# Moving picks, shared experts and score batches in a fused vision block with 16 experts

## What was changed

Scores run three batches ahead in place of two (AHEAD). The steps of half A's choice are redistributed over the batches: the lists give the steps after each of the 8 batches of groups 2 and 3, and the four steps among the last key tiles are taken out. TensorE runs ten matmuls on the zeroed tile gm before the first real one. In the last block TensorE waits before the shared expert's group 2 until 24 steps of half B are done; the last two gate and up products of the shared expert's group 3 are issued after the turning of the indices, and its down product inside expert 0's turn. The id copies of half A move ahead of half B's steps. The scatter of each half waits for its own half, and the last expert's second half is accumulated in another bank.

```diff
-PICKS_2 = [0, 0, 2, 2, 2, 2, 2, 4]
-PICKS_3 = [2, 2, 2, 2, 2, 2, 6, 6]
-PICKS_RING = 4
+PICKS_2 = [0, 0, 1, 1, 1, 1, 8, 8]
+PICKS_3 = [0, 0, 1, 1, 1, 1, 9, 9]
+WARM = 10
+PACE = 24
-AHEAD = 2
+AHEAD = 3
...
                 sp.wait_ge(s_id, 1)
+                sp.wait_ge(s_tok1, 1)
                 sp.dma_start(gm[:, 0:E], gateT[0:DM, :]).then_inc(s_watt, 16)
...
+                pe.wait_ge(s_id, 1)
+                for n in range(WARM):
+                    pe.matmul(B[7][:, 0:128], gm[:, :], gm[:, :], start=True, stop=True)
                 tok1(0)
...
-                        if g == NG - 1 and k >= NQK - PICKS_RING:
-                            first_picks.steps(1)
...
+            def result(e, u, h):
+                if h == 1 and isinstance(e, int) and e == E - 1:
+                    return B[4][0:HC, 0:D]
+                return B[6 + u][0:HC, h * 256:h * 256 + D]
...
                 for g in range(1, NG):
+                    if g == 2:
+                        pe.wait_ge(s_top, PACE)
                     gate_up_sh(g, 0)
                     down_sh(g - 1)
-                    gate_up_sh(g, 1)
-                    gate_up_sh(g, 2)
-                down_sh(NG - 1)
-                pe.wait_ge(s_sda, NG * NT)
-
+                    if g < NG - 1:
+                        gate_up_sh(g, 1)
+                        gate_up_sh(g, 2)
+
+                pe.wait_ge(s_sda, (NG - 1) * NT)
                 pe.wait_ge(s_pick, 4)
...
                 ins.then_inc(s_topT, 1)
+                gate_up_sh(NG - 1, 1)
+                gate_up_sh(NG - 1, 2)
+                pe.wait_ge(s_sga, NG * KS)
                 pe.wait_ge(s_idx, 2)
...
+                    if e < 2:
+                        pe.wait_ge(s_sda, NG * NT)
...
+                        if h == 0:
+                            ins.then_inc(s_y0, 1)
                     ins.then_inc(s_y, 1)
...
                     gate_up(e, u, 0)
-                    if not isinstance(e, int) or e > 0:
+                    if e == 0:
+                        down_sh(NG - 1)
+                    else:
                         down(*((i, 0) if u else (i - 1, 1)))
...
                     output_sh(g - 1)
-                    item(g, 1)
-                    item(g, 2)
-                output_sh(NG - 1)
+                    if g < NG - 1:
+                        item(g, 1)
+                        item(g, 2)
                 act.wait_ge(s_top, ROUNDS // TURNS_B * (2 * TURNS_B + 1))
...
+                item(NG - 1, 1)
+                item(NG - 1, 2)
...
                     silu(e, u, 0)
+                    if isinstance(e, int) and e == 0:
+                        output_sh(NG - 1)
                     silu(e, u, 1)
...
                 def scatter(e):
-                    pool.wait_ge(s_ys, 2 * e + 2)
                     wait(pool, s_scat, e * 32)
                     for h in range(2):
+                        pool.wait_ge(s_ys, 2 * e + h + 1)
...
-                for e in range(2):
-                    gather(e)
+                gather(0)
+                product(NG - 1, 1)
+                product(NG - 1, 2)
+                gather(1)
+                gather(2)
                 residual(NG - 1)
...
+                ids(idA, topiA, TURNS_A)
+                dve.wait_ge(s_sc, NG + 1)
+                dve.wait_ge(s_stB, 2)
+                Pick(dve, statesB, stateB[:, :], topsB, topiB, s_top).steps(picks(TURNS_B))
+
                 rev = slice(None, None, -1)
                 ids(idB, topiB, TURNS_B)
-                ids(idA, topiA, TURNS_A)
...
-                    dve.wait_ge(s_y, e + 1)
+                    last = isinstance(e, int) and e == E - 1
+                    dve.wait_ge(s_y0 if last else s_y, e + 1)
...
+                        if last and h == 1:
+                            dve.wait_ge(s_y, e + 1)
-                        dve.tensor_scalar(ys[u][:, h, :], B[6 + u][0:HC, h * 256:h * 256 + D],
+                        dve.tensor_scalar(ys[u][:, h, :], result(e, u, h),
```

More of the change, by code:

```diff
@@ L1131, in vit_moe_kernel @@
             s_wdl = sem("s_wdl")
+            s_y0 = sem("s_y0")
             s_y = sem("s_y")
@@ L1216, in _ @@
                 for g in range(1, NG):
+                    if g == 2:
+                        pe.wait_ge(s_top, PACE)
                     gate_up_sh(g, 0)
                     down_sh(g - 1)
-                    gate_up_sh(g, 1)
-                    gate_up_sh(g, 2)
-                down_sh(NG - 1)
-                pe.wait_ge(s_sda, NG * NT)
+                    if g < NG - 1:
+                        gate_up_sh(g, 1)
+                        gate_up_sh(g, 2)
+                pe.wait_ge(s_sda, (NG - 1) * NT)
                 pe.wait_ge(s_pick, 4)
                 for h in range(2):
-                    ins = pe.transpose(B[5][0:HC, h * E:(h + 1) * E], topf[:, h * HC:(h + 1) * HC], ident[0:E, 0:E])
+                    ins = pe.transpose(B[7][0:HC, 256 + h * E:256 + (h + 1) * E], topf[:, h * HC:(h + 1) * HC],
+                                       ident[0:E, 0:E])
                 ins.then_inc(s_topT, 1)
@@ L1229, in _ @@
                 for h in range(2):
-                    ins = pe.transpose(B[4][0:HC, h * E:(h + 1) * E], tops[:, h * HC:(h + 1) * HC], ident[0:E, 0:E])
+                    ins = pe.transpose(B[6][0:HC, 448 + h * E:448 + (h + 1) * E], tops[:, h * HC:(h + 1) * HC],
+                                       ident[0:E, 0:E])
                 ins.then_inc(s_topT, 1)
+                gate_up_sh(NG - 1, 1)
+                gate_up_sh(NG - 1, 2)
+                pe.wait_ge(s_sga, NG * KS)
                 pe.wait_ge(s_idx, 2)
@@ L1272, in down @@
                                 pe.wait_ge(s_act, e * ITEMS + ITEMS)
-                            ins = pe.matmul(B[6 + u][0:HC, h * 256:h * 256 + D], a[:, k, h * HC:(h + 1) * HC],
+                            ins = pe.matmul(result(e, u, h), a[:, k, h * HC:(h + 1) * HC],
                                             w[:, k, :], start=(n == 0), stop=(n == len(parts) - 1))
+                        if h == 0:
+                            ins.then_inc(s_y0, 1)
                     ins.then_inc(s_y, 1)
@@ L1440, in _ @@
                     residual(g - 1)
-                    product(g, 1)
-                    product(g, 2)
+                    if g < NG - 1:
+                        product(g, 1)
+                        product(g, 2)
                 pool.wait_ge(s_idx, 1)
@@ L1460, in _ @@
                 pool.wait_ge(s_x3out, 16 * NT * NG)
-                for e in range(2):
-                    gather(e)
+                gather(0)
[3 more added lines that the diff above has]
+                gather(2)
                 residual(NG - 1)
-                for e in range(2, XAHEAD):
+                for e in range(3, XAHEAD):
                     gather(e)
@@ L1479, in _ @@
                 first_picks.steps(picks(TURNS_A) - first_picks.n)
-                dve.wait_ge(s_sc, NG + 1)
-                dve.wait_ge(s_stB, 2)
-                Pick(dve, statesB, stateB[:, :], topsB, topiB, s_top).steps(picks(TURNS_B))
                 def ids(o, topi, turns):
@@ L1505, in _ @@
                 dve.wait_ge(s_topT, 1)
-                dve.tensor_copy(idx[:, :, :], B[5][0:HC, 0:2 * E].rearrange("p (h e) -> p h e", h=2)).then_inc(s_idx, 1)
+                dve.tensor_copy(idx[:, :, :], B[7][0:HC, 256:256 + 2 * E].rearrange("p (h e) -> p h e", h=2)).then_inc(s_idx, 1)
                 dve.wait_ge(s_topT, 2)
-                dve.tensor_copy(scr[:, :, :], B[4][0:HC, 0:2 * E].rearrange("p (h e) -> p h e", h=2)).then_inc(s_idx, 1)
+                dve.tensor_copy(scr[:, :, :], B[6][0:HC, 448:448 + 2 * E].rearrange("p (h e) -> p h e", h=2)).then_inc(s_idx, 1)
                 dve.wait_ge(s_idx, 2)
```

## The program it belongs to

```python
h = relu(relu(tokens @ W1 + b1) @ W2 + b2)              # 768 -> 768 -> 192
qkv = layernorm(h) @ W_qkv + b_qkv                      # 8 heads of 192
attn = softmax(q @ k.T) / sqrt(192)                     # 36 tokens per image
h = h + (attn @ v) @ W_proj + b_proj
x = layernorm(h)
scores = sigmoid(x @ gate_weight.T)
topk_score, topk_ids = top_k(scores.T, 144)             # per expert
xg = x[topk_ids]
out = (silu(xg @ Wg) * (xg @ Wu)) @ Wd * topk_score
y = zeros.at[topk_ids].add(out)
shared = silu(x @ Ws_g.T) * (x @ Ws_u.T) @ Ws_d.T
h = h + y + shared
```

## Where the time went without the edit

| what | before |
|---|---|
| median time (3 runs, 592.02 to 593.84) | 593.32 us |
| profiled execution: its own time, and its span | 591.94 us, 590.1 us |
| mean granted TensorE clock | 0.962 |
| TensorE busy (matmul) | 522.3 us (89%) |
| VectorE busy | 315.1 us (53%) |
| ScalarE, GpSimd busy | 239.6 us, 219.5 us |
| granted clock, 340 to 345 us | 0.50 |
| granted clock, 372 to 380 us | 0.50 |
| first matmul starts at | 7.66 us |
| first half-B pick, last half-B pick ends | 379.68 us, 413.04 us |
| first matmul of expert 0 | 422.96 us |
| last matmul ends, span ends | 578.29 us, 590.1 us |

### Profiler output for the unedited kernel

One profiled execution on the slowest core, in us unless ns is written; L12 is line 12 of the kernel. 1 busy time (PEld: TensorE's weight loads), 2 busy tenths in 40 slices (PEclk: granted clock), 3 DMA queues, 4 the chain that ended last, 5 costly groups with the idle time before them and its releaser, 6 DMA issues. The chain is left out here.

```text
span 590.1 us, 11885 instructions
## 1 busy us (share of the span) xinstructions
PE 522.3 (89%) x4491; PEld 499.9 (85%) x4491; DVE 315.1 (53%) x731; ACT 239.6 (41%) x502; POOL 219.5 (37%) x226
## 2 busy tenths in 40 slices
PE   4998989989789979998997799598499999999991
PEld 4997979879789879988996799498399999999991
DVE  3153232464631662267837776799266565666650
ACT  4462322208564855574556253543232313232220
POOL 1214040405462035204510243765554646453232
PEclk9999999999999999999999879599699999999997
DMA  8714140158232003200320000921158899988830
GB/s 310 230 61 159 70 158 5 53 225 207 67 62 61 17 1 62 60 16 0 60 60 15 1 0 0 267 78 32 38 152 229 191 225 204 207 223 204 209 57 10
DMA packets 29023, 63.20 MB, mean 107 GB/s; under 512 B 4468, under 2 KB 18484, under 8 KB 28980
## 3 DMA queue, kind: packets, MB, share of 16 engines
q1 hardware_dynamic: 24376, 59.10, 35.8%
q0 software_dynamic: 4608, 3.55, 5.0%
HBM read 52.02 MB, written 10.62 MB: 106 GB/s over the span
## 5 line engine op out<-in xcount | busy, mean ns | idle before, releaser
L1256 PE MATMUL bank<-xgm,wgm 128*128 128x144 f32 x384 | 81.5, 294 | 1.3 <-ACT xgm L1365 0.5
L1257 PE MATMUL bank<-xgr,wgr 128*128 128x144 f32 x384 | 79.2, 288 | 0.0
L1457 POOL DMA_INDIRECT out<-ys,idx x32 | 48.5, 1517 | 73.7 <-DVE ys L1535 68.8
L939 POOL TENSOR_TENSOR pr<-pr,ri 72x288 f32<-72x288 f32 x32 | 21.2, 664 | 122.2 <-DVE ri L1012 121.8
L1370 ACT ACTIVATE sl<-bank 128x288 f32<-128x288 f32 x48 | 19.7, 410 | 106.3 <-PE bank L1257 106.2
L1256 PEld LDWEIGHTS bank<-xgm,wgm 128*128 128x128 f32 x384 | 60.2, 192 | 2.3 <-issue 1.4
L1257 PEld LDWEIGHTS bank<-xgr,wgr 128*128 128x128 f32 x384 | 60.8, 192 | 0.0
L779 PE MATMUL bank<-pt,vp 72*128 72x72 f32 x256 | 48.8, 287 | 7.6 <-ACT os L899 7.4
L432 PE MATMUL bank<-xh,w1h 128*128 128x288 f32 x144 | 44.5, 309 | 7.7 <-DVE w1l L555 7.7
L1273 PE MATMUL bank<-wdh,ah 128*72 128x192 f32 x192 | 49.8, 259 | 0.7 <-DVE al L1526 0.7
L1518 DVE TENSOR_TENSOR act<-bank,sl 128x288 f32<-128x288 f32 x48 | 22.0, 458 | 51.4 <-ACT sl L1370 51.4
(11 more groups left out here) (213 smaller groups left out, 1586.5 us busy)
## 6 DMA issues: line engine op xcount, KB each, us to landing
wgm<-in_Wgu SPq DMA_DIRECT2D x16, 768.0 KB, 6.1
wd<-in_Wd SPq DMA_DIRECT2D x16, 576.0 KB, 9.0
v_scratch<-vtok SPq DMA_DIRECT2D x9, 768.0 KB, 3.3
vp<-v_scratch SPq DMA_DIRECT2D x8, 864.0 KB
wgr<-in_Wgu SPq DMA_DIRECT2D x16, 384.0 KB, 8.2
xraw<-in_xT SPq DMA_DIRECT2D x3, 864.0 KB, 6.0
vtok<-in_W SPq DMA_DIRECT2D x6, 384.0 KB, 6.7
x3Tm<-in_Wqp SPq DMA_DIRECT2D x6, 384.0 KB, 4.7
```

The costliest lines, as they stand in the source:

```text
L939: pool.tensor_tensor(pr[:, b % 4, :, :], pr[:, b % 4, :, :], ri[:, b % 4, :].unsqueeze(2).broadcast_to([PAIR, BP, PAIR]), ALU.mult).then_i ...
L1256: pe.matmul(o, wgm[u][:, f:f + 128], xgm[u][:, :], start=True, stop=False)
L1257: ins = pe.matmul(o, wgr[u][:, f:f + 128], xgr[u][:, :], start=False, stop=True)
L1457: pool.indirect_dma_start(out_rows, bass.IndirectOffsetOnAxis(ap=idx[:, h, e:e + 1], axis=0), ys[e % 2][:, h, :], None, compute_op=ALU.add ...
```

## Measured

The edit cost 2.1% of the run time.

The changed kernel takes 607.0 us (median of 4 runs, 606.45 to 610.14). The kernel before, timed beside it, takes 593.58 us. The ratio is 1.021, with a 95% interval of 1.012 to 1.030, so it is slower beyond the noise, though the loss may be a little under 2%. The profiled execution took 606.45 us, with a span of 604.6 us. The span grew by 14.5 us, and the mean granted clock fell from 0.962 to 0.940.

The account below looks back on a forecast made before the run. TensorE was taken to bound most of the kernel (522 us busy of 590), VectorE the part around the change. Gains of 6.5 + 1.9 + 3 + 1.3 + 1.8 = 14.5 us gave 579 us, range 573 to 586.

Parts of the forecast that it names:

- The third batch of scores: Attention: a third batch of scores fills part of TensorE's 5.4 us wait for normalised probabilities, gaining 3 us.
- The clock behind the waits: Fourth group's attention: slow clock after TensorE's waits (0.50 from 340 to 345 us), counted within the 6.5 us gain.
- Fewer picks between the batches: Fourth group's attention: one choice step or none per batch removes stalls and the slow clock after them, 6.5 us.
- No picks among the key tiles: Key tiles: without choice steps there, TensorE's 2.8 us wait for km falls to 0.9 us, saving 1.9 us.
- The warmed start: Kernel start: the warmed clock saves 1.3 us, limited by the weights' low parts.
- The last scatter: Kernel end: the first half is scaled and scattered while the second is still multiplied, saving 1.8 us.
- The last block up to there: Between attention and final scatter: earlier flattening and ids against the moved down product and pacing wait, counted as zero.
- The rival: End of attention: late picks overrun, delay both closings and idle TensorE, pacing delays indices; about 597 us, chance of slower 0.04.

## Review

### Why the prediction was wrong

The forecast was 579 us (573 to 586), faster by 14.5 us; the kernel took 607.0 us, against 593.6 us before. Main cause of the outcome: running the scores three batches ahead, which costs 21.4 us inside the changed kernel (607.0 us, against 585.6 us with two). It was forecast to gain 3 us. That is the step that failed.

- **The third batch of scores (forecast: 3 us gained).** The sum read TensorE's wait for the normalised probabilities, 5.4 us in all, as what the lead would fill, and that wait did fall, to 1.8 us. What was left out is ScalarE's order. Its exponentials run ahead by the same constant, each can only start when VectorE has centred its batch (one per 2.0 us), and the first copy of turned probabilities and the first output are written behind them. So in the first three groups these came 1.8 to 2.0 us later, TensorE waited 1.8 us for the output (2.0 us for the copy in group 0), and in every group a wait of 1.2 us arose in the step where the lead had used up the scores. With the exponentials alone put back to two ahead, ten runs of the kernel had a median of 593.5 us, and seven of them took 588.2 to 594.5 us. With those put back and five unread matmuls in the second wait it took 582.3 us.
- **The clock behind the waits (in the sum only for what it gave back).** In group 1 TensorE's waits in the attention grew from 2.6 to 4.3 us, but the group lengthened by 4.7 us. After each of the two long waits the granted clock fell to 0.50, and matmuls started at the slow pace for some 3.3 us each time. With ScalarE's late order left as it was and twelve unread matmuls per group in the two waits, the clock stayed at 1.00 in three of four groups and the kernel took 591.2 us, 15.8 us less than the changed one: about three quarters of the 21.4 us. The forecast knew the fall in group 3 but did not ask whether the new order would make such falls in the others.
- **Fewer picks between the batches (forecast: 6.5 us in group 3).** The mechanism was right and the size nearly so, and both were hidden by the third batch: with scores two ahead group 3 takes 36.55 us instead of 42.35, 5.8 us less. With three ahead it takes 41.20 us, against 49.05 us in the kernel before with three ahead, so against the kernel before as it was (42.35 us) only 1.15 us are seen. The forecast took off 1.3 us for two query tiles that the last group lacks, but with two ahead it is no shorter than the group before it (36.54 us): it has a 0.77 us wait for the low parts of the last outputs that the others don't show. The 20 picks behind the last sums fit with 4.6 us to spare, and with two ahead, where they are 19, with 0.8 us.
- **No picks among the key tiles (forecast: 1.9 us).** TensorE's wait for the last key tiles (km) fell from 2.8 to 0.9 us, and the stretch from the closing sum to the next first maximum by 2.96 us, 23.36 to 20.40. The other 1.1 us goes with the clock, which before was 0.66 from 323 to 325 us and 0.50 from 325 to 327 us.
- **The warmed start (forecast: 1.3 us).** 1.07 us. The first real matmuls start 0.13 us apart instead of 0.24. TensorE waits 1.01 us ahead of them for the weights' low parts, the limit that was named, and behind the first nine 1.44 us for the second half of the input's low parts, which was not.
- **The last scatter (forecast: 1.8 us).** From the last scaling after the last matmul to the end 10.35 us instead of 11.8, so 1.45 us. The two scalings now start 1.6 us apart, the first while the second half is still multiplied.
- **The last block up to there (forecast: zero).** From the last closing sum to the scaling that waits for the last matmul 210.7 us instead of 209.3, so 1.4 us worse. TensorE's wait for the first 24 steps of the second half of the choice left it idle for 6.7 us, and the shared expert's down product before the last ended so late that ScalarE's flattening of the chosen scores began no earlier against the closing sum (VectorE's comparison of the halves, which needs it, follows 47.01 us after the sum, before 46.69). The parts of this were not tried one by one.
- **The sum without the third batch.** The other terms add up to 11.5 us. With two ahead the change gained 8.0 us (585.6 us; the ratio of 0.986 says the same), so it would have fallen short of the forecast even then.
- **The rival.** The forecast's way to the other side gave 597 us, by picks that overrun and delay both closings. They did not: in the changed kernel VectorE stood idle for 9.3 and 4.6 us ahead of the last two closing sums. That the kernel got slower came true by another path. The chance of 0.04 for slower was too low for a change that alters the order of work on three engines at once.

### What to carry to other kernels

A constant that sets how far a pipeline runs ahead sets the order on every engine that uses it. Before raising it, write out each in-order engine's first few items and count which item the next engine waits for is now behind one more slow producer. Then look at the end of the loop, where the work that was issued early is missing. Price a wait of TensorE by the slow stretch behind it too: here 1.7 us more of waits lengthened a group by 4.7 us.

### What the runs showed of the hardware

- Short waits were followed by a fall of TensorE's clock. A 1.81 us wait ending at 226.7 us was followed by 0.50 between 229 and 231 us, and a 1.23 us wait ending at 237.2 us by 0.50 between 239 and 241 us. A pair of 0.94 and 0.44 us in the kernel before, at 212 and 214 us, was followed by 1.00 throughout. The clock came back while TensorE was busy without a break.
- The length of a wait does not settle it. In group 0 the kernel before and the changed kernel with scores two ahead have the same waits (0.96, 0.52, 0.66, 1.08 us); the first kept 1.00, the second fell to 0.50 from 165 to 167 us. At the start of the changed kernel waits of 1.01 and 1.44 us, ending at 7.27 and 10.17 us, were followed by matmuls 0.13 us apart, the full rate. What decides between a fall and none stays open.
- How long it stays low differs: in group 0 of the changed kernel it was 0.50 from 161 to 165 us and again from 175 to 183 us, and there the loss was 7.8 us, against 3.4 us in group 0 of the kernel before with the same third batch and the same two long waits (1.97 and 1.24 us).
- Matmuls whose result nobody reads hold the clock up. With the exponentials two ahead, five of them per group in the 1.23 us wait took the mean clock of groups 1 to 3 from 0.96 to 1.00 and each of these groups from about 38.0 to 36.6 us. Ten on a zeroed tile, from 1.89 to 6.26 us, had the first real matmuls at full rate from 7.5 us on. The Trainium skill says in "TensorE: Matmul & The Clock Gate", section "What's actually happening", that slow is the state at rest and activity releases it; the start of this trace agrees, 0.13 us between matmuls of 288 columns against 0.24 us without them.
